# A transformer layer on eight cores: new orders on all engines, in which the whole norm of tile 0 comes in front of tile 1's

**Trace summary.** One profiled execution on the slowest core, in us unless ns is written; L12 is line 12 of the kernel. 1 busy time (PEld: TensorE's weight loads), 2 busy tenths in 40 slices (PEclk: granted clock), 3 DMA queues, 4 the chain that ended last, 5 costly groups with the idle time before them and its releaser, 6 DMA issues.

```text
span 169.5 us, 3600 instructions; the slowest of 8 cores (167.6 to 169.5 us)
## 1 busy us (share of the span) xinstructions
PE 154.2 (91%) x1412; PEld 142.2 (84%) x1412; DVE 89.4 (53%) x224; ACT 82.2 (48%) x152; POOL 84.2 (50%) x82
## 2 busy tenths in 40 slices
PE   6289878787999999999999999989999999999983
PEld 5066667476999999999999999959989999999972
DVE  5216986686386855347357526686334242342342
ACT  3025896467675659364526954644123232322320
POOL 5010991117984969589898984200333333323320
PEclk9999985899999999999999999999999999999999
DMA  6899999999200000000000000001000000000001
GB/s 114 204 301 310 280 281 297 248 277 273 104 4 0 4 0 0 4 2 0 0 4 0 6 0 0 4 0 62 0 6 0 0 0 4 0 0 4 0 0 62
DMA packets 6898, 12.10 MB, mean 71 GB/s; under 512 B 737, under 2 KB 1762, under 8 KB 6882
## 3 DMA queue, kind: packets, MB, share of 16 engines
q1 hardware_dynamic: 6882, 11.88, 24.7%
HBM read 11.36 MB, written 0.52 MB: 70 GB/s over the span
## 4 chain that ended last, share of the span: by engine, by line
PE 77%; DVE 6%; ACT 6%; DMA 3%; issue 3%; POOL 2%; SPq 1%; DVEq 0%; ACTq 0%; POOLq 0%
PE hb L1159 35%; PE y L1203 9%; PE scores L1203 9%; PE scores L1013 6%; DMA xs<-x 3%; PE hb L997 3%; PE ops L1013 3%; PE scores L1074 2%; PE ops L1022 2%; PE ops L1108 2%; PE y L1187 1%; PE ops L1098 1%; ACT w_hi L244 1%; POOL w_lo L489 1%; PE ops L1118 1%
## 5 line engine op out<-in xcount | busy, mean ns | idle before, releaser
L1159 PE MATMUL hb<-xt,w_hi 128*128 128x256 f32 x352 | 57.3, 285 | 0.0
L507 POOL TENSOR_TENSOR g<-g,spread 128x512 f32<-128x512 f32 x22 | 28.4, 1289 | 49.5 <-ACT g L330 35.5
L489 POOL TENSOR_TENSOR w_lo<-loaded,w_hi 128x512 fp32r<-128x512 f32 (+3 forms) x36 | 46.8, 1325 | 7.3 <-ACT w_hi L244 7.3
L1159 PEld LDWEIGHTS hb<-xt,w_hi 128*128 128x128 f32 x352 | 48.0, 189 | 0.2
L1159 PE MATMUL hb<-xt,w_lo 128*128 128x256 f32 x176 | 35.1, 280 | 0.0
L340 ACT ACTIVATE g_hi<-hb 128x512 fp32r<-128x512 f32 (+1 forms) x26 | 15.1, 580 | 32.4 <-DVE hb L773 17.1
L779 DVE TENSOR_TENSOR g_lo<-hb,g_hi 128x512 fp32r<-128x512 f32 (+1 forms) x26 | 17.4, 669 | 24.0 <-ACT g_hi L340 23.8
L1159 PEld LDWEIGHTS hb<-xt,w_lo 128*128 128x128 f32 x176 | 27.1, 189 | 0.0
L773 DVE TENSOR_TENSOR hb<-hb,g 128x512 f32<-128x512 f32 x22 | 15.3, 696 | 20.1 <-POOL g L507 10.5
L330 ACT ACTIVATE g<-hb 128x512 f32<-128x512 f32 (+1 forms) x26 | 15.0, 577 | 22.0 <-PE hb L1159 14.7
L244 ACT ACTIVATE w_hi<-loaded 128x512 fp32r<-128x512 f32 (+3 forms) x36 | 21.9, 641 | 0.0
(11 more groups left out here) (134 smaller groups left out, 236.0 us busy)
## 6 DMA issues: line engine op xcount, KB each, us to landing
loaded<-weights SPq DMA_DIRECT2D x33, 256.0 KB, 5.8
w_att<-weights SPq DMA_DIRECT2D x4, 256.0 KB, 5.7
loaded<-weights SPq DMA_DIRECT2D x1, 384.0 KB, 8.6
loaded<-weights SPq DMA_DIRECT2D x1, 368.0 KB, 7.1
loaded<-weights SPq DMA_DIRECT2D x1, 352.0 KB, 7.7
xs<-x SPq DMA_DIRECT2D x2, 128.0 KB, 4.1
xs<-x SPq DMA_DIRECT2D x1, 256.0 KB, 9.1
out<-xs SPq DMA_DIRECT2D x1, 256.0 KB, 2.2
```

The source lines that it names most:

```text
L489: tt(w_lo[:, piece_cols(k)], loaded[k][:], w_hi[:, piece_cols(k)].bitcast(F32), ALU.subtract).then_inc(piece_lo_p, 1)
L507: tt(g[:], g[:], spread[UNITS[k][1]][:].rearrange("p q t -> p (q t)"), ALU.mult).then_inc(scaled_done, 1)
L1159: last = mm(bank[:, q * PT:(q + 1) * PT], w[:, first:first + P], xt[p][:, part, k2, :], start=w is w_hi and part == 0 and k2 == 0, stop=w ...
```

**Starting point.**

- median of 3 runs: 171.33 us (171.2 to 173.63)
- the profiled execution: 171.32 us, span of its slowest core 169.5 us
- spans of cores 0 to 7: 169.5, 169.2, 169.5, 167.6, 169.4, 168.6, 169.0, 169.0 us
- mean granted TensorE clock: 0.98 on all but core 3 (0.99)
- busy in the span, core 2: TensorE matmul 154.2 us (91%), VectorE 89.4 (53%), ScalarE 82.2 (48%), GpSimd 84.2 (50%)
- weights and x loaded: 12.10 MB moved in all, nearly all of it in the first quarter of the span

**Task.**

```python
def _layernorm(x, axis=-1, eps=1e-05):
    m = mean(x); v = var(x)
    return (x - m) / jnp.sqrt(v + eps)

# attention, 16 heads of 16
qkv = (x @ W_qkv).reshape(b, s, 3, 16, 16)
scores = einsum('bshd,bsHd->bshH', q, k) / sqrt(16)
w = softmax(scores, axis=-1)
attn = einsum('bshH,bsHd->bshd', w, v).reshape(b, s, 256)
x = x + attn @ W_out + b_out        # its input is _layernorm(x)

# routed FFN, 16 experts of 176, plus a shared one of 352
scores = sigmoid(xt @ gate_w.T)     # best 2 of 4 groups, then best 4 experts
weights = chosen / sum(chosen)
g = silu(xt @ W1[e].T) * (xt @ W3[e].T) * combine[:, e]
y = sum over e of g @ W2[e].T
z = (silu(xt @ Ws1.T) * (xt @ Ws3.T)) @ Ws2.T
x = x + y + z                       # its input xt is _layernorm(x)
```

**Modification.** Only the four lists of calls change. No function, no tile, no wait inside a function and no load is touched, and SyncE's list stays as it is. One filler behind values(1) and one behind attended(1, 1) are left out; every other call is there as often as before. The parts of the diff that the text speaks of, by engine:

```diff
 VectorE
             statistics(0, 0)
+            moments(0, 0)
+            variance(0, 0)
+            centred(0)
             statistics(0, 1)
-            moments(0, 0)
+            qk_transposed(0, 0)
             moments(0, 1)
-            centred(0)
             centred(1)
-            variance(0, 0)
-            variance(0, 1)
-            qk_transposed(0, 0)
             qk_transposed(0, 1)
             v_transposed(0)
-            statistics(0, 2)
+            variance(0, 1)
             maximum(0)
...
             divided(0, 0)
+            statistics(0, 2)
             divided(0, 1)
             divided(0, 2)
...
-            statistics(0, 3)
             n2_lo(0)
             divided(1, 0)
             divided(1, 1)
+            routing(0, 0)
+            moments(0, 2)
             divided(1, 2)
-            routing(0, 0)
+            statistics(0, 3)
...
             routing(0, 6)
+            gated(0)
+            routing(0, 7)
+            routing(0, 8)
             centred(3)
+            routing(0, 9)
             statistics(1, 1)
...
+            finish_first()
             routing(3, 5)
+            gated(14)
 GpSimd
             inverse_deviation(0, 0)
+            add_bias(0)
+            inverse_deviation(0, 1)
             split_piece(0)
-            inverse_deviation(0, 1)
             split_piece(1)
             split_piece(2)
-            add_bias(0)
+            add_bias(1)
             split_piece(3)
             split_piece(4)
-            add_bias(1)
             inverse_deviation(1, 0)
-            inverse_deviation(0, 2)
-            inverse_deviation(0, 3)
-            inverse_deviation(1, 1)
             split_piece(5)
             split_piece(6)
+            add_bias(2)
+            inverse_deviation(1, 1)
             split_piece(7)
+            inverse_deviation(0, 2)
             split_piece(8)
 ScalarE
             values_out(0)
+            bias_out()
             n1_out(1)
-            bias_out()
             split_piece(0)
+            qk_out(1, 0)
             split_piece(1)
             split_piece(2)
+            qk_out(1, 1)
+            values_grouped(0)
+            softmax_exp(0, 0)
+            values_out(1)
+            softmax_exp(0, 1)
             split_piece(3)
...
             router_exp(0)
+            silu(0)
+            at_out(1)
...
-            silu(3)
+            silu(4)
             g_split(3)
 TensorE
             qk(0, 1)
+            values(0)
             n1_transposed(1)
-            values(0)
             bias_spread()
...
             values(1)
-            filler(1)
             attended(0, 0)
...
             attended(1, 1)
-            filler(1)
             up(0, 0)
+            up(0, 1)
             att_transposed(1)
             projection(1)
-            up(0, 1)
             g_transposed(0)
+            down(0)
             n2_transposed(1)
-            down(0)
+            comb_spread(0)
+            up(1, 0)
             n1_transposed(2)
...
             up(14, 0)
             comb_spread(2)
+            down(13)
             up(14, 1)
-            down(13)
+            up(15, 0)
             g_transposed(14)
-            up(15, 0)
+            down(14)
+            comb_spread(3)
             up(15, 1)
-            comb_spread(3)
             up(16, 0)
-            down(14)
             up(16, 1)
             down(15)
```

More of the change, by code:

```diff
@@ L369, in _ @@
             split_piece(11)
-            softmax_exp(1, 0)
-            x1_out(0)
             split_piece(12)
-            softmax_exp(1, 1)
-            n2_hi(0)
+            g_split(0)
+            x1_out(1)
+            n2_hi(1)
             split_piece(13)
+            spread_out(0)
             split_piece(14)
-            router_exp(0)
-            at_out(1)
-            silu(0)
+            silu(1)
+            n1_out(2)
+            router_exp(1)
             split_piece(15)
-            x1_out(1)
+            qk_out(2, 0)
@@ L382, in _ @@
+            qk_out(2, 1)
             split_piece(16)
-            g_split(0)
-            n2_hi(1)
+            g_split(1)
+            n1_out(3)
             split_piece(17)
[L386 to L389, removed]
+            silu(2)
+            spread_out(1)
+            values_out(2)
+            g_split(2)
             split_piece(18)
-            g_split(1)
-            qk_out(2, 0)
             split_piece(19)
-            n1_out(3)
@@ L395, in _ @@
-            silu(2)
+            silu(3)
+            values_grouped(2)
             split_piece(20)
[L397 to L400, removed]
             split_piece(21)
-            silu(3)
             split_piece(22)
-            values_grouped(2)
+            silu(4)
             g_split(3)
-            silu(4)
+            g_split(4)
+            silu(5)
             split_piece(23)
-            qk_out(3, 0)
+            softmax_exp(2, 0)
@@ L409, in _ @@
+            g_split(5)
+            softmax_exp(2, 1)
+            silu(6)
             split_piece(24)
-            softmax_exp(2, 0)
             split_piece(25)
[L412 to L416, removed]
             split_piece(26)
-            qk_out(3, 1)
             g_split(6)
-            values_out(3)
             split_piece(27)
             silu(7)
+            at_out(2)
+            silu(8)
+            g_split(7)
@@ L423, in _ @@
+            x1_out(2)
+            qk_out(3, 0)
             split_piece(28)
-            at_out(2)
-            x1_out(2)
+            n2_hi(2)
             split_piece(29)
-            g_split(7)
-            silu(8)
             split_piece(30)
+            g_split(8)
+            values_out(3)
+            qk_out(3, 1)
             silu(9)
-            g_split(8)
+            silu(10)
             split_piece(31)
             split_piece(32)
+            g_split(9)
+            silu(11)
             split_piece(33)
-            g_split(9)
@@ L436, in _ @@
-            n2_hi(2)
-            silu(10)
+            g_split(10)
             softmax_exp(3, 0)
+            split_piece(34)
+            g_split(11)
             values_grouped(3)
-            g_split(10)
-            split_piece(34)
             softmax_exp(3, 1)
-            silu(11)
-            g_split(11)
             silu(12)
+            at_out(3)
             split_piece(35)
-            at_out(3)
             silu(13)
             router_exp(2)
+            x1_out(3)
             g_split(12)
-            x1_out(3)
@@ L461, in _ @@
             g_split(15)
+            g_split(16)
             silu(17)
-            g_split(16)
             g_split(17)
@@ L469, in _ @@
             silu(20)
+            silu(21)
             g_split(20)
-            silu(21)
+            g_split(21)
             silu(22)
-            g_split(21)
             g_split(22)
@@ L866, in _ @@
             routing(1, 6)
+            g_rest(1)
+            variance(0, 3)
             routing(1, 7)
+            qk_transposed(2, 1)
             routing(1, 8)
             routing(1, 9)
-            g_rest(1)
             routing(1, 10)
@@ L879, in _ @@
             g_rest(2)
+            gated(3)
             maximum(2)
             shift(2, 0)
+            g_rest(3)
             score_transposed(2, 0)
[L883 to L887, removed]
             gated(4)
             g_rest(4)
+            shift(2, 1)
+            score_transposed(2, 1)
+            gated(5)
             divided(2, 0)
             divided(2, 1)
-            gated(5)
+            divided(2, 2)
             g_rest(5)
             gated(6)
-            divided(2, 2)
-            v_transposed(3)
[L897 to L903, removed]
+            g_rest(6)
+            residual(2)
+            statistics(1, 2)
+            gated(7)
+            moments(1, 2)
+            variance(1, 2)
+            g_rest(7)
+            gated(8)
+            normalised(2)
+            n2_lo(2)
+            qk_transposed(3, 0)
+            g_rest(8)
+            qk_transposed(3, 1)
+            gated(9)
+            v_transposed(3)
+            g_rest(9)
+            gated(10)
             maximum(3)
-            gated(8)
-            variance(1, 2)
             shift(3, 0)
-            g_rest(8)
             score_transposed(3, 0)
-            normalised(2)
-            gated(9)
-            g_rest(9)
             shift(3, 1)
-            n2_lo(2)
+            g_rest(10)
+            gated(11)
             score_transposed(3, 1)
-            gated(10)
-            g_rest(10)
+            g_rest(11)
             divided(3, 0)
-            gated(11)
             divided(3, 1)
             divided(3, 2)
-            g_rest(11)
             gated(12)
@@ L926, in _ @@
             routing(2, 0)
+            moments(1, 3)
             routing(2, 1)
             routing(2, 2)
-            moments(1, 3)
+            variance(1, 3)
             routing(2, 3)
-            variance(1, 3)
+            g_rest(12)
             routing(2, 4)
-            g_rest(12)
             routing(2, 5)
@@ L957, in _ @@
             routing(3, 8)
```

(2 more changed lines are left out.)

140 lines of the change are left out of this document (64 added, 76 removed).

**Estimate beforehand.** TensorE was taken as the bound, so its earlier start is kept: 3.1 us from the start, minus 0.4 in the middle, plus 1.0 at 110 to 126 us gives 3.7, from 171.3 to 167.6 us, range 165.2 to 170.4.

**Effect.** Faster: a run takes 3.2% less time than it did.

The changed kernel takes 166.47 us (median of 4 runs, 166.31 to 166.71) against 171.31 us in the same session: ratio 0.9682, 95% interval 0.9611 to 0.9753. The forecast was 167.6 us in 165.2 to 170.4: a gain of 3.7 us was forecast and 4.8 came.

The account below looks back on a forecast made before the run.

Parts of the forecast that it names:

- The bound, and that a head start is kept: TensorE bounds 45.37 to 110 us with 0.2 us idle, so a head start there is kept to the end.
- The start, 3.1 us: First norm: transposes at 5.35 in place of 8.46, first product at 6.5; a lead of 3.1 us up to up(1, 1).
- statistics(0, 2), priced at 0.43 us of loss: VectorE, tile 0's softmax: statistics(0, 2) put between divided(0, 0) and divided(0, 1) costs 0.43 us.
- The deviation of tile 1, "buys nothing": GpSimd computing tile 1's deviation ahead of the first w_lo piece alone buys nothing, VectorE being busy from 17.04 to 24.24.
- The low clock level from 22 to 27 us: att_transposed(0) to statistics(1, 0), 5.1 us, runs at TensorE's low clock level again after attended(0, 0) waits about 1.4 us.
- Rival two: The clock doesn't fall at the wait where core 2 dropped, so the start could win 2 us more: 165.6 us, chance 0.14.
- The middle, 0.4 us lost: From 45 to 110 us the other queues keep up with TensorE except for 0.4 us lost, bounds 0 and 1.5.
- its work is the same in both kernels, and only its start can move: Where TensorE is the bound, from 45.37 to 110 and 126 to 164.26 us, only its start can move.
- The stretch of the router, 1.0 us: 110 to 126 us: up and down products fill the waits for tile 3's routing, 1.0 us won, bounds 0 and 1.3.
- 0.3 us of idle left: Of TensorE's 1.3 us idle time in 110 to 126 us, the new order leaves 0.3 us.
- The first rival: The lead is eaten by a late clock rise, the middle and no gain in 110 to 126: 169.9 us, chance 0.30.
- The slower rival: With two fillers fewer the level falls near 31 us and stays down through 40: 175.1 us, chance 0.06.

Follow-up runs that it names:

- front_of_four_lists: The kernel before with the changed orders of all four engine lists up to the dots of tile 0, everything behind as before: median 170.23 us, ratio 0.9872.
- the test of the old tail: The changed kernel with the old orders from up(14, 0), router_exp(2), routing(2, 0) and piece 35 on: 167.02 us, ratio 0.9700.
- front_statistics_and_scalar: The kernel before with the four lists' changed fronts, statistics(0, 2) behind divided(0, 0), and ScalarE's changed order up to softmax_exp(0, 1): 166.38 us, ratio 0.9714.
- level_held_up: The changed kernel with five more fillers in TensorE's idle time around attended(0) and dots(1): 165.12 us, ratio 0.9646.

**Why the prediction was right, and where it was off.**

**The bound, and that a head start is kept.** Right. 5.2 us at 40.20, 4.8 us at the end. What lies between was not only a matter of the start, as the paragraph on the middle shows. It rested on cores 2 and 3 of one execution, and the two cores at full clock in the changed kernel repeat it.

**The start, 3.1 us.** The place was right: transposes at 4.95 for a forecast of 5.35, first product at 5.85 for 6.5. So this was 3.5 us (on core 2 the fillers took 3.55 and not 3.78 us; on cores with 3.78 the transposes still start at 5.13). The size was not. The prediction named the early rise of the level as worth up to 1.9 us and took nothing of it; on core 2 eight instructions gave 3.78 - 2.25 = 1.5. A wait of 1.0 us ahead of values(0) took much of that back, and the lead at maximum(0) was 4.5 us where 3.5 were forecast. This is the term that was mis-sized most. It varies from core to core: seven of the eight had the early rise, core 0 had none of it.

**statistics(0, 2), priced at 0.43 us of loss.** Wrong in its meaning. The sum carried the lead through maximum(0) without asking what the old order would have done there. It is this move, with the six calls on ScalarE, that lets the lead through at all: 3.22 us of waiting when the one is undone, and all the gain beyond some 2 us when neither is made (front_of_four_lists). The forecast was not harmed, since both moves are in the change, but its list of what matters was.

**The deviation of tile 1, "buys nothing".** Wrong by 0.8 us, by the row of qk_out(1, 0) above and the time from maximum(0) to divided(0, 0). It was taken for hidden because VectorE was busy from 17.04 to 24.24 in the old trace. In the new one VectorE is 4.5 us earlier, and ScalarE's exponentials behind qk_out(1, 0) end TensorE's wait before attended(0).

**The low clock level from 22 to 27 us.** Right that it falls again on the slowest core, with about the same wait (1.60 us) ahead of it, and it comes back near 25. It was taken to last to statistics(1, 0), as before; it ended sooner, and att_transposed(0) to statistics(1, 0) took 4.2 us (21.66 to 25.83) in place of 5.1, 0.9 us that the forecast did not have. Rival two, the level kept up, happened on cores 6 and 7 and brought them 2.3 us; as the prediction said, the slowest core sets the time. The Trainium skill (TensorE: Matmul & The Clock Gate, Why this matters for your kernels) warns against idle gaps between bursts. With fillers in these gaps no core lost the level there and the median fell by 1.3 us, which agrees; cores 6 and 7 of the changed kernel kept the level over the same gap of 1.60 us.

**The middle, 0.4 us lost.** Cover held: TensorE idles 0.24 us in 63, and up(11, 0) does start right behind g_rest(9) as forecast (chain of waits: the low part ends at 89.54, up starts at 89.59). att_transposed(3) starts at 100.02, before it was 104.42, so 0.8 of the 5.2 us were gone there. Busy time by stretch, from the end of up(1, 1) to att_transposed(3), before and then after:

```profile
45.37:104.42 59.05, 58.88 (x624) 56.95 (x623) 34.76 (x70) 37.16 (x66) 47.67 (x40) 1.00 0.01 2
...
40.20:100.02 59.82, 59.58 (x623) 57.22 (x621) 35.47 (x71) 38.00 (x68) 46.18 (x40) 1.00 0.06 18
```

Idle time grew by only 0.07 us (0.17 to 0.24); TensorE was busy 0.70 us longer with the same calls. So the step "its work is the same in both kernels, and only its start can move" failed here. A routed product directly behind dots or attended costs 1.6 in place of 1.42 us. Three stand so in the old order (at 68.81, 85.46 and 100.11), five in the new one (at 50.34, 63.92, 66.16, 89.59 and 98.38), which accounts for 0.4; what the rest is stays open.

**The stretch of the router, 1.0 us.** Half: 0.5 us by the test of the old tail. The step that failed is "0.3 us of idle left": 1.14 us were left (16.00 - 14.86), among them the 0.67 ahead of down(14), which nothing covers directly behind g_transposed(14), and the 0.43 ahead of g_transposed(13).

**Sum.** Forecast 3.1 - 0.4 + 1.0 = 3.7. Measured in its terms: 5.2 at up(1, 1), 0.8 lost in the middle, 0.5 won in the tail, near 4.8 at the end. The start brought 2.1 us more than its term, the middle and the tail 0.9 less than theirs. The gain of 4.8 lies outside the forecast's own band of 3.0 to 4.6 and inside the range; that it came so near is in part luck, since misses of opposite sign met. The first rival's sum is also off: 3.7 - 2.6 is 1.1, and no term leads to 1.7. The slower rival, the level down again from 31 us, did not come: no core has less than 1.00 after 30.

**What to carry to other kernels.**

When a change gives a chain a head start, follow the old order along it and ask at every call on every queue which load it waits for and when that lands: a load that was always in time becomes the wait, and no row of the old trace shows it. Such waits stand in parallel, so removing one of two shows nothing until the other is gone too. An order of lists like this is best tested by cutting it where both versions have done the same calls: here a few moved calls in the first 20 us, most of them on VectorE and ScalarE, carry the gain, and the several hundred others next to none of it.

**What the runs showed of the hardware.**

The granted clock of TensorE fell on some cores and not on others of the same program in the same execution, at gaps of the same length: behind 1.60 us of waiting ahead of attended(0) it fell on six of eight cores in the changed kernel, behind 1.17 us on three of eight in front_statistics_and_scalar, and on none with five fillers in the gaps. At the lower level dots(1) costs 2.35 and not 1.47 us, and in the changed kernel the spans of the two cores that keep their clock are 1.4 to 2.4 us shorter than the others. It can also fall earlier, while the products of tile 1 run: cores 2 and 7 had 0.57 to 0.59 in 14 to 16 us in level_held_up, ahead of the added fillers. Products that run at the slower level at the start show a granted clock of 1.00 in the record (5.07 us for twelve instructions on core 0), so in the first microseconds the duration of an instruction tells the level and the clock's column doesn't.

A routed product of twelve instructions took 1.42 us behind its own kind and 1.6 directly behind the small products of dots or attended, though TensorE did not wait in between.
